# An audio block on eight cores: where the second chunk's exponentials, log sums and attention state are worked out

## The chip, the cores and the metric

One Trainium2 chip, a program on all 8 of its cores. Each core computes one sequence of the batch; the cores share nothing. The metric is the device time of the slowest core, in microseconds (us).

Engines are named as in the profile: PE is TensorE (PEld its weight loads), DVE VectorE, ACT ScalarE, POOL GpSimd, SP the engine that issues most DMAs.

## The reference

Per core the input is one sequence of 750 tokens by 128 features, f32. Three stages follow one another:

```python
# 1. token mixing
h = silu(conv1x1(x)); h = silu(conv3(h)); h = conv1x1(h)       # 128 -> 64 -> 64 -> 128
y = layer_norm(h + x)
y = layer_norm(ff2(gelu(ff1(y))) + y)
x = max over 3 neighbouring tokens                             # 748 tokens are left
# 2. decayed linear attention, 8 heads of 16
q, k, v = split(x @ qkv_w.T);  q = (elu(q) + 1) / 4;  k = elu(k) + 1
log_l = log(0.9 + 0.1 * sigmoid(x @ decay_w.T + decay_b))
c = clip(cumsum(log_l over tokens), -50, 50)
k = k * exp(-c);  q = q * exp(c)
num = q . cumsum(k v^T);  den = q . cumsum(k) + 1e-6
o = (num / den) @ out_w.T;  x = x + o * rsqrt(mean(o*o)) * scale
# 3. mixture of experts
f = layer_norm(x)
group = argmax(f @ group_gate);  e = f @ expert_gate (4 experts of that group)
p = softmax(e);  top 2 of p, divided by their sum
x = x + shared(f) + sum over the chosen experts of p_e * (swiglu(f) @ expert_e + bias_e)
```

The residual sums around stages 2 and 3 are part of the block (the tile `held` carries them).

## The kernel before

The 748 tokens are cut in two **chunks** of 384 and 364 tokens (`c` is 0 or 1), each of three tiles of 128. A chunk goes through 40 named **steps** (`STEPS`): `compress conv ln1 y ff1 ln2 z pool ln3 hn v qk ktm cum`, then attention `s0 s1 n0 s2 n1 t0 n2 t1 t2 at out`, then `res f gate h0 h1 h2 h3 shared cnt e0 .. e5`. Below, `f.0` is step f of chunk 0 and `h2.1` step h2 of chunk 1.

Each engine has its own generator of a chunk's steps, and a string of `ORDERS` says, written out by hand for each engine, which chunk's next step comes (`0`, `1`, or `w` for a piece of weight preparation). So every engine is an in-order queue of both chunks' steps, woven differently on each, and all waits are semaphores. The chunks meet in three places: the pooling at their border, the running log sum `cum`, and the attention state.

`keep_busy` (L367) puts **fills** into PE's queue: matmuls of 256 columns on a zero tile whose results nobody reads. `FILLS` holds how many stand ahead of which step of which chunk. Nothing tells PE to skip a fill: a fill costs nothing where PE would have waited, and its whole length where not.

The places that the change touches:

- **Log sums, step cum** (L514 to L529 on PE). Within a chunk the cumulative sum is a triangular matmul (L525) plus matmuls with ones (L527) that add each earlier tile's sum to the later tiles. Chunk 1 begins with three more of L527, one for each tile of chunk 0, each over all 24 columns. DVE clips the result (L976), ACT takes the exponential (L766), DVE scales v by it into `vd` (L979).
- **State** (L996 to L1003 on DVE, L567 to L578 on PE). After each tile but the last of chunk 1, DVE masks the product k^T v (L1000) and adds the state so far of the same chunk (L1003). The first tile of chunk 1 adds nothing. Step t (`turn`) multiplies q by the states: chunk 1 uses chunk 0's last state (L572) for each of its three tiles, and its own earlier state (L576) for tiles 1 and 2.
- **Softmax exponential, step gate on ACT** (L791 to L793). ACT waits for the logits, runs Exp, and then loads the table for Silu; steps h0 to h3 follow with a Silu each (L799). DVE uses the exponentials in h1 (L1096, L1097), then sums in h2 and weights `comb` in h3. Exp and Silu stand in different tables, so each change of function costs a table load.
- `mask` (L993) on DVE writes the masked scores of a tile, two halves; PE's `scores(j)` (L540) reuses the two banks and waits for the masks of tile j-1 before it.
- `hidden` on PE (L634, L635, L639): step h2 waits for the first product of DVE's L1080, h3 for the second.

Of the kernel before, what the change touches and what calls it, by code (L numbers as in the profile page):

```python
# [57 lines left out]
def _layout():  # L58
# [34 lines left out]
    PE="00w101010010100100010100100010110001010100111110010011001101000111101101110110111",  # L93
    ACT="00101001010100010010001100100101010100101111001001110001010010111110110111010111",
    DVE="010ww0010w101010ww0w00w1011000w010ww010111000w001110100111110001100100110111110110011100111",
    POOL="0001101000000ww01w1110100w1101w00ww0000111101110001w101011010100010111100011110010110111",
# [6 lines left out]
    dict(compress=14, y=9, ln2=3, z=3, pool=2, ln3=2, hn=14, v=3, ktm=6, cum=2, s0=1, f=24, gate=4, h0=1, cnt=3, e0=1),  # L103
    dict(y=18, ln2=1, pool=5, cum=1, out=4, f=11, gate=6, h0=1, e5=6),
# [21 lines left out]
def build(nc, wpack, wsplit, brow, bexp, x, out):  # L126
    with ExitStack() as ctx:
# [12 lines left out]
        def vec(name, p0=0, p1=D):  # L140
# [29 lines left out]
        cum = both("cum", [D, TILES, HEADS])  # L170
        ktm = both("k_tm", [D, TILES, D])
# [36 lines left out]
        w_first, w_next, w_rest, w_staged, b_in, pads, busy_ready, made, padded, folded_pe, folded, b_split, w_high, w_low, stored = (  # L208
            ctx.enter_context(nc.semaphore(n)) for n in (
                "w_first", "w_next", "w_rest", "w_staged", "b_in", "pads", "busy_ready", "made", "padded", "folded_pe", "folded", "b_split", "w_high", "w_low",  # L210
                "stored"))
# [47 lines left out]
        def state_steps(j):  # L259

            return 2 * j + 1
# [34 lines left out]
        def _(pool):  # L296
# [24 lines left out]
            def steps(c):  # L321
                s = {n: S[n][c] for n in SIGNALS}

                for name in STEPS:
                    if name in ("ln1", "ln2", "ln3"):
                        pool.wait_ge(s["var_ready"], int(name[2]))
                        TT(rstd[c][:, :], var[c][:, :], w("halfneg"), ALU.pow).then_inc(s["rstd_ready"], 1)  # L327
                    if name == "res":

                        pool.wait_ge(s["var_ready"], 4)  # L330
                        TT(rrms[c][:, :], ss[c][:, :], w("halfneg"), ALU.pow).then_inc(s["rstd_ready"], 1)
# [28 lines left out]
        def _(pe):  # L360
# [23 lines left out]
            def steps(c):  # L384
# [133 lines left out]
                if c:  # L518
                    pe.wait_ge(S["log_ready"][0], 1)
                earlier = [(0, j, 0) for j in range(TILES)] if c else []  # L520
                earlier += [(c, j, j + 1) for j in range(TILES - 1)]
                for n, (of, j, first) in enumerate(earlier):
                    if (of, j) == (c, 0):
                        pe.wait_ge(s["log_ready"], 1)
                        mm(place, w("tri"), logl[c][:, :, :], start=n == 0, stop=False, skip_group_check=True)  # L525
                    rows = rows_of(of, j)
                    last = mm(place[:, first:TILES, :], w("ones", p1=rows),  # L527
                              logl[of][0:rows, j, :].unsqueeze(1).broadcast_to([rows, TILES - first, HEADS]),
                              start=(of, j) == (0, 0) and c == 1, stop=(of, j) == (c, TILES - 2), skip_group_check=True)  # L529
# [14 lines left out]
                def attend(j):  # L544
# [5 lines left out]
                    else:  # L550
                        pe.wait_ge(s["num_copied"], j)
                        pe.wait_ge(s["state_ready"], max(1, state_steps(j - 1) - 1))
# [13 lines left out]
                def turn(j):  # L566
# [3 lines left out]
                    if c:  # L570
                        pe.wait_ge(S["state_ready"][0], state_steps(TILES - 1))
                        mm(place, q[c][:, tile(j)], state[TILES - 1][:, :], start=first, stop=False, skip_group_check=True)  # L572
                        first = False
                    if j:
                        pe.wait_ge(s["state_ready"], state_steps(j - 1))
# [117 lines left out]
        def _(act):  # L693
# [5 lines left out]
            def steps(c):  # L699
# [91 lines left out]
                act.wait_ge(s["route"], 2)  # L791
                A(rt[c][1][:, :, :, :], rt[c][0][:, :, :, :], ACT.Exp).then_inc(s["route_exp"], 1)
                nc.scalar.preload_act_table_set("silu_and_others")  # L793
                yield "gate"
                for u in range(4):
# [15 lines left out]
                    yield f"h{u}"  # L811
                yield "shared"
# [22 lines left out]
        def _(dve):  # L835
# [84 lines left out]
            def steps(c):  # L920
# [74 lines left out]
                def keep_state(j):  # L995
                    if keeps_state(c, j):  # L996
# [4 lines left out]
                        if j:  # L1001
                            dve.wait_ge(s["state_ready"], state_steps(j) - 1)
# [224 lines left out]
```

## Time and profile before

| | us |
|---|---|
| median of 3 runs | 103.97 (103.74 to 104.11) |
| the profiled execution: its own time | 104.12 |
| its span on the slowest core (core 6), first to last instruction | 102.3 |
| spans of the eight cores | 101.3 to 102.3 |
| PE busy | 96.6 (94%) |
| DVE, ACT, POOL busy | 62.4, 46.1, 35.9 |

Some 1.8 us of the time lie outside the span. A row of a timeline gives start, length, engine, line, what is written and read, and in brackets how long the engine stood idle before it and what released it. Matmuls overlap in a timeline, so their lengths can't be added; the chain of waits gives each piece the time that it adds, and its pieces can be.

### The profile page before, as it was taken

Reading aid. Unit: us, or ns where it says so; the run is one execution under the profiler, and the core shown is the slowest. Engines: PE = TensorE matmul, PEld = TensorE weight load, DVE = VectorE, ACT = ScalarE, POOL = GpSimd, SP = SyncE. Lnnn points to the kernel's source line nnn. Section 1 sums busy time; section 2 is a strip of 40 time slices with the busy share of each in tenths; the row PEclk is TensorE's granted clock in tenths of the full one; section 3 lists DMA queues with packets and bytes.
Section 4 is the critical chain, followed back from the end, with each engine's and each line's share of the span. In section 5 each row is a group of like instructions: output and inputs, shape, how many; then the busy total and the mean of one; then the engine's idle time right before and its main releaser. Section 6 shows DMA issues by size and latency. Waiting matters only on the chain.

```text
span 102.3 us, 1894 instructions; the slowest of 8 cores (101.3 to 102.3 us)
## 1 busy us (share of the span) xinstructions
PE 96.6 (94%) x688; PEld 79.2 (77%) x688; DVE 62.4 (61%) x202; ACT 46.1 (45%) x137; POOL 35.9 (35%) x60
## 2 busy tenths in 40 slices
PE   4999999999999999999999989999999999999960
PEld 4944779889859656787548979999899889888850
DVE  4603268690379878686596944994664697408281
ACT  5033579138774343572311049255079656133600
POOL 4700301404970077003023030333303297407780
PEclk9999999999999999999999999999999999999999
DMA  2989920000000000000000000000000000000011
GB/s 18 276 196 263 317 91 6 0 0 0 0 6 6 0 0 0 0 0 6 0 0 0 0 6 0 0 0 0 0 3 0 6 3 26 26 0 0 0 51 48
DMA packets 1750, 3.47 MB, mean 34 GB/s; under 512 B 205, under 2 KB 1483, under 8 KB 1613
## 3 DMA queue, kind: packets, MB, share of 16 engines
q1 hardware_dynamic: 1597, 3.25, 11.9%
q10 hardware_dynamic: 144, 0.11, 0.4%
q8 instruction: 5, 0.08, 0.4%
q14 instruction: 4, 0.03, 0.1%
HBM read 2.97 MB, written 0.38 MB: 33 GB/s over the span
## 4 chain that ended last, share of the span: by engine, by line
PE 88%; DVE 6%; ACT 1%; issue 1%; DVEq 0%
PE PS L367 17%; PE PS L540 7%; PE PS L683 5%; PE PS L685 5%; PE PS L684 5%; PE PS L402 4%; PE PS L561 3%; PE PS L634 3%; PE PS L635 3%; PE PS L639 3%; PE PS L391 3%; PE PS L653 3%; PE PS L580 2%; PE PS L424 2%; PE PS L408 2%; PE PS L555 2%
## 5 line engine op out<-in xcount | busy, mean ns | idle before, releaser
L367 PE MATMUL PS<-busy 128*128 128x256 f32 x145 | 24.5, 307 | 1.5 <-DVE busy L839 1.5
L367 PEld LDWEIGHTS PS<-busy 128*128 128x128 f32 x145 | 20.5, 203 | 2.2 <-DVE busy L839 1.5
L327 POOL TENSOR_TENSOR rstd<-var,weights 128x3 f32<-128x3 f32 x6 | 5.2, 866 | 23.0 <-ACT squares L706 23.0
L318 POOL TENSOR_TENSOR w_lo<-split_staged,w_hi 128x384 fp32r<-128x384 f32 x8 | 8.1, 1022 | 6.3 <-DVE w_hi L914 6.3
L826 ACT ACTIVATE scores<-PS,comb 128x128 f32<-128x128 f32 x20 | 5.7, 368 | 9.2 <-PE PS L685 9.2
L683 PE MATMUL PS<-w_hi,h_hi 128*128 128x512 f32 (+1 forms) x26 | 9.9, 379 | 0.0
L684 PE MATMUL PS<-w_lo,h_hi 128*128 128x512 f32 (+1 forms) x26 | 9.8, 377 | 0.0
L685 PE MATMUL PS<-w_hi,h_lo 128*128 128x512 f32 (+1 forms) x26 | 9.8, 377 | 0.0
L993 DVE TENSOR_TENSOR scores<-PS,weights 128x512 f32<-128x512 f32 x12 | 7.7, 686 | 2.0 <-PE PS L540 1.9
L1119 DVE SCALAR_TENSOR_TENSOR held<-PS,comb,held 128x128 f32<-128x128 f32 x12 | 4.1, 345 | 7.0 <-PE PS L685 6.9
L540 PE MATMUL PS<-q_own,k 64*128 64x512 f32 x24 | 7.6, 641 | 0.0
L926 DVE TENSOR_TENSOR normed<-PS,rstd 128x384 f32<-128x384 f32 x6 | 3.3, 554 | 5.3 <-POOL rstd L327 5.3
L706 ACT ACTIVATE squares<-PS 128x130 f32<-128x130 f32 x18 | 4.8, 275 | 3.3 <-PE PS L480 3.0
L347 POOL TENSOR_TENSOR scores<-scores 128x256 f32<-128x256 f32 x5 | 3.7, 735 | 5.6 <-ACT scores L826 5.6
L685 PEld LDWEIGHTS PS<-w_hi,h_lo 128*128 128x128 f32 x26 | 4.9, 188 | 1.0
L684 PEld LDWEIGHTS PS<-w_lo,h_hi 128*128 128x128 f32 x26 | 4.9, 188 | 0.8
L683 PEld LDWEIGHTS PS<-w_hi,h_hi 128*128 128x128 f32 x26 | 4.9, 188 | 0.8
L634 PE MATMUL PS<-f_hi,w_hi 128*128 128x384 f32 x16 | 5.5, 342 | 0.0
L635 PE MATMUL PS<-f_hi,w_lo 128*128 128x384 f32 x16 | 5.4, 336 | 0.0
L774 ACT ACTIVATE num<-PS 128x256 f32<-128x256 f32 x6 | 2.3, 380 | 5.1 <-PE PS L561 5.1
L337 POOL TENSOR_TENSOR f_lo<-f,f_hi 128x384 fp32r<-128x384 f32 x2 | 2.0, 1002 | 7.1 <-DVE f_hi L1062 7.1
L341 POOL TENSOR_TENSOR h_lo<-q_exp,h_hi 128x384 fp32r<-128x384 f32 x2 | 2.0, 1008 | 6.4 <-ACT h_hi L802 6.4
(203 smaller groups left out, 225.3 us busy)
## 6 DMA issues: line engine op xcount, KB each, us to landing
split_staged<-wsplit SPq DMA_DIRECT2D x1, 1536.0 KB, 11.0
weights<-wpack SPq DMA_DIRECT2D x1, 705.0 KB, 7.9
out<-held SPq DMA_DIRECT2D x4, 64.0 KB
x<-x_cm SPq DMA_DIRECT2D x1, 192.5 KB, 3.4
x<-x_cm SPq DMA_DIRECT2D x1, 183.5 KB, 4.3
weights<-wpack SPq DMA_DIRECT2D x1, 161.0 KB, 3.3
weights<-wpack ACTq DMA_DIRECT2D x1, 104.0 KB, 3.6
out<-held SPq DMA_DIRECT2D x1, 63.0 KB
```

What stands on the lines that cost most here:

```text
L318: TT(w_lo[:, cols], staged[:, cols], w_hi[:, cols].bitcast(F32), ALU.subtract).then_inc(w_low, 1)
L327: TT(rstd[c][:, :], var[c][:, :], w("halfneg"), ALU.pow).then_inc(s["rstd_ready"], 1)
L367: mm(PS[:, CB * c + FREE_BANK[name], 0:BUSY], busy[:, 0:D], busy[:, :], start=True, stop=True)
L540: mm(PS[:, B + 2 + r, :].rearrange("p (a n) -> p a n", a=GH), k[c][rows, tile(j)], q_own[c][rows, :, tile(j)], start=True, stop=True, tile ...
L634: mm(dst, part(name, 0, lo, hi), f_hi[c][:, :], start=True, stop=False)
L635: mm(dst, part(name, 1, lo, hi), f_hi[c][:, :], start=False, stop=False)
L683: mm(dst, hi, part("expert_out", 0, *cols), start=hh == 0, stop=False)
L684: mm(dst, hi, part("expert_out", 1, *cols), start=False, stop=False)
L685: last = mm(dst, lo, part("expert_out", 0, *cols), start=False, stop=hh == 1)
L706: last = A(junk[c][:, j, 0:width], bank(c, (2, 1, 3)[n], j * width, (j + 1) * width), ACT.Square, scale=D ** -0.5, accum_out=var[c][:, j:j ...
L826: last = A(prod[c][k % 2][:, e, :], bank(c, 1, e * D, (e + 1) * D), ACT.Identity, scale=comb[c][:, j, 1, e:e + 1])
L993: V.tensor_tensor(sm[c][j % 2][:, b, :, :], src, causal, ALU.mult).then_inc(s["masked"], 1)
```

## The change

1. **Exponentials of chunk 1 later.** On ACT the Exp of chunk 1 moves from step gate to behind its last Silu (after h3), and the explicit load of the Silu table in chunk 1 goes. On DVE the six small operations that use it move from h1, h2 and h3 to behind h3. Chunk 0 stays as it was.
2. **Carried log sum.** GpSimd adds the three tiles of chunk 0's logs into `logl_sum` (two operations of 8 columns), and chunk 1's step cum begins with one matmul with ones over 24 columns in place of three.
3. **Carried state.** Chunk 1's first state gets chunk 0's last one added on DVE, so that tiles 1 and 2 of chunk 1 need one matmul with a state where there were two.
4. **New orders and fills.** All four strings are new. The fills go from 92 to 96 in chunk 0 and from 53 to 36 in chunk 1, 145 to 132 in all; the largest moves are named in the prediction.

```diff
-    PE="00w101010010100100010100100010110001010100111110010011001101000111101101110110111",
+    PE="00w101010010101001001100001000110001010101110010100111001101000101111101111010111",
...
-    dict(compress=14, y=9, ln2=3, z=3, pool=2, ln3=2, hn=14, v=3, ktm=6, cum=2, s0=1, f=24, gate=4, h0=1, cnt=3, e0=1),
-    dict(y=18, ln2=1, pool=5, cum=1, out=4, f=11, gate=6, h0=1, e5=6),
+    dict(compress=12, conv=2, y=7, ln2=3, z=4, ln3=1, hn=16, v=1, cum=6, s0=1, at=3, f=30, cnt=6, e0=1, e1=3),
+    dict(ln1=1, y=13, ff1=1, ln2=1, pool=2, cum=1, out=4, f=9, e5=4),
...
-        def state_steps(j):
-
-            return 2 * j + 1
+        def state_steps(c, j):
+
+            return 2 * j + 1 + c
...
+                    if name == "ktm" and c == 0:
+
+                        pool.wait_ge(s["log_ready"], 1)
+                        last_rows = rows_of(0, TILES - 1)
+                        TT(logl_sum[:, :], logl[0][:, 0, :], logl[0][:, 1, :], ALU.add).then_inc(logl_summed, 1)
+                        pool.wait_ge(logl_summed, 1)
+                        TT(logl_sum[0:last_rows, :], logl_sum[0:last_rows, :], logl[0][0:last_rows, TILES - 1, :],
+                           ALU.add).then_inc(logl_summed, 1)
...
                 if c:
-                    pe.wait_ge(S["log_ready"][0], 1)
-                earlier = [(0, j, 0) for j in range(TILES)] if c else []
...
+                    pe.wait_ge(logl_summed, 2)
+                    mm(place, w("ones"), logl_sum[:, :].unsqueeze(1).broadcast_to([D, TILES, HEADS]), start=True,
+                       stop=False, skip_group_check=True)
...
-                    if c:
-                        pe.wait_ge(S["state_ready"][0], state_steps(TILES - 1))
+                    if c and j == 0:
+                        pe.wait_ge(S["state_ready"][0], state_steps(0, TILES - 1))
                         mm(place, q[c][:, tile(j)], state[TILES - 1][:, :], start=first, stop=False, skip_group_check=True)
...
-                        if j:
-                            dve.wait_ge(s["state_ready"], state_steps(j) - 1)
+                        if c and j == 0:
+                            dve.wait_ge(S["state_ready"][0], state_steps(0, TILES - 1))
+                        if c or j:
+                            dve.wait_ge(s["state_ready"], state_steps(c, j) - 1)
                             V.tensor_tensor(now, now, state[c * TILES + j - 1][:, :], ALU.add).then_inc(s["state_ready"], 1)
...
+                if c == 0:
+                    exponentials()
+                    nc.scalar.preload_act_table_set("silu_and_others")
                 yield "gate"
...
                     yield f"h{u}"
+                if c:
+                    exponentials()
                 yield "shared"
...
                 yield "h3"
+                if c:
+                    chosen_exp()
+                    chosen_sums()
+                    chosen_weights()
                 yield "shared"
```

Where the orders differ most for what follows. **PE, from the last rows before chunk 0's attention scores.** L480/L489 and L396/L405 on `h_1` are step ln3 of chunk 1, L540/L547 the scores. Before:

```order
L367 MATMUL PS<-busy 128x256 x5
L414 MATMUL PS<-brow_r,ones2 128x390
L367 MATMUL PS<-busy 128x256 x2
L525 MATMUL PS<-logl_0,weights 128x24
L527 MATMUL PS<-logl_0,weights 128x16
L527 MATMUL PS<-logl_0,weights 128x8
L367 MATMUL PS<-busy 128x256
L540 MATMUL PS<-q_own_0,k_0 128x512 x2
L480 MATMUL PS<-weights,h_1 128x130 x3
L396 MATMUL PS<-weights,h_1 128x128 x3
L540 MATMUL PS<-q_own_0,k_0 128x512 x2
```

and now:

```order
L376 MATMUL PS<-busy 128x256 x2
L423 MATMUL PS<-brow_r,ones2 128x390
L489 MATMUL PS<-weights,h_1 128x130 x3
L405 MATMUL PS<-weights,h_1 128x128 x3
L405 MATMUL PS<-weights,k_0 128x128 x3
L376 MATMUL PS<-busy 128x256 x6
L532 MATMUL PS<-logl_0,weights 128x24
L534 MATMUL PS<-logl_0,weights 128x16
L534 MATMUL PS<-logl_0,weights 128x8
L376 MATMUL PS<-busy 128x256
L547 MATMUL PS<-q_own_0,k_0 128x512 x4
L400 MATMUL PS<-weights,normed_1 128x128 x3
```

Step ln3 of chunk 1 stands ahead of the log sums, and the scores of tiles 0 and 1 follow each other with nothing between them.

**PE, around chunk 0's step f.** L391/L400 transposes `f_normed_0`, L555 and L561 (L562, L568) on chunk 1's tiles are n0 and n1, L572 with L580 is t0. Before:

```order
L540 MATMUL PS<-q_own_1,k_1 128x512 x2
L555 MATMUL PS<-vd_1,k_tm_1 128x136
L561 MATMUL PS<-scores_11,vd_1 32x128 x8
L572 MATMUL PS<-state_2,q_1 128x136
L580 MATMUL PS<-weights,num_10 128x68 x2
L367 MATMUL PS<-busy 128x256 x24
L391 MATMUL PS<-weights,f_normed_0 128x128 x3
L367 MATMUL PS<-busy 128x256 x4
L414 MATMUL PS<-brow_r,ones2 128x30
L615 MATMUL PS<-weights,f_0 128x10 x3
```

and now:

```order
L547 MATMUL PS<-q_own_1,k_1 128x512 x2
L376 MATMUL PS<-busy 128x256 x30
L400 MATMUL PS<-weights,f_normed_0 128x128 x3
L562 MATMUL PS<-vd_1,k_tm_1 128x136
L568 MATMUL PS<-scores_11,vd_1 32x128 x8
L423 MATMUL PS<-brow_r,ones2 128x30
L622 MATMUL PS<-weights,f_0 128x10 x3
L579 MATMUL PS<-state_2,q_1 128x136
L587 MATMUL PS<-weights,num_10 128x68 x2
L641 MATMUL PS<-f_hi_0,w_hi 128x384
```

Steps n1 and t0 of chunk 1 went from ahead of the fills to behind the transposes, the fills ahead of the transposes went from 24 to 30, and the four behind them went.

**ACT, from chunk 1's step f** (`f_1`) **to its log of counts.** `max2_1` and `n3_1` are written by the four Silus, `rt1_1` by the Exp. Before:

```order
L788 ACTIVATE f_1<-PS,weights 128x384
L792 ACT_TABLE_LOAD
L792 ACTIVATE rt1_1<-rt0_1 128x24
L793 ACT_TABLE_LOAD
L799 ACTIVATE max2_1<-PS 128x384
L799 ACTIVATE n3_1<-PS 128x384
L802 ACTIVATE h_hi_10<-q_exp_1 128x384
L799 ACTIVATE max2_1<-PS 128x384
L802 ACTIVATE h_hi_11<-k_exp_1 128x384
L808 ACTIVATE counts_1<-rt3_1 128x3x8 x2
L799 ACTIVATE n3_1<-PS 128x384
```

and now:

```order
L795 ACTIVATE f_1<-PS,weights 128x384
L839 ACTIVATE scores_00<-PS,comb_0 128x128 x4
L810 ACTIVATE max2_1<-PS 128x384
L810 ACTIVATE n3_1<-PS 128x384
L813 ACTIVATE h_hi_10<-q_exp_1 128x384
L810 ACTIVATE max2_1<-PS 128x384
L813 ACTIVATE h_hi_11<-k_exp_1 128x384
L819 ACTIVATE counts_1<-rt3_1 128x3x8 x2
L810 ACTIVATE n3_1<-PS 128x384
L800 ACT_TABLE_LOAD
L800 ACTIVATE rt1_1<-rt0_1 128x24
L827 ACTIVATE counts_cm_1<-PS 128x384
```

Both table loads ahead of the first Silu are gone, and one load and the Exp stand behind the last Silu, ahead of the copy of the transposed counts.

## Rows read from the trace of the kernel before

**Rows 1.** The page: busy time of each engine, and the chain's shares.

```profile
PE 96.6 (94%) x688; PEld 79.2 (77%) x688; DVE 62.4 (61%) x202; ACT 46.1 (45%) x137; POOL 35.9 (35%) x60
...
PE 88%; DVE 6%; ACT 1%; issue 1%; DVEq 0%
```

**Rows 2.** Core by core: a fast and the slowest one.

```profile
core 3: 101.3 us, clock 0.995
...
core 6: 102.3 us, clock 1.000
```

**Rows 3.** Timeline, core 6, start: fills, first weights, first matmuls.

```profile
1.52 3.36 PE L367 MATMUL PS<-busy 128*128 128x256 f32 x14 [1.52 <-DVE busy L839]
...
4.32 0.30 DVE L859 COPY twice<-weights 128x4 f32<-128x4 f32 x1 [0.41 <-DMA weights<-wpack]
...
4.80 0.90 PE L424 MATMUL PS<-x,weights 128*64 128x384 f32 x1
```

**Rows 4.** Chain of waits (start, time added, what), scores of chunk 0.

```profile
34.36 0.87 PE PS L480 x6
35.23 0.33 PE PS L396 x3
35.55 1.30 PE PS L540 x4
```

**Rows 5.** Timeline, DVE: both masks of chunk 0's tile 0.

```profile
34.39 1.29 DVE L993 TENSOR_TENSOR scores<-PS,weights 128x512 f32<-128x512 f32 x2
```

**Rows 6.** Chain of waits: carried log sums, and a carried state.

```profile
46.32 0.63 PE PS L527 x6
...
63.29 0.23 PE PS L572 x2
```

**Rows 7.** Chain of waits: from chunk 1's scores to chunk 0's gate.

```profile
52.54 1.10 PE PS L540 x4
53.64 0.43 PE PS L555 x2
54.07 0.57 PE PS L561 x16
54.65 0.43 PE PS L572 x2
55.07 0.40 PE PS L580 x4
55.47 2.92 PE PS L367 x24
58.39 0.34 PE PS L391 x3
...
59.48 0.84 PE PS L615 x6
```

**Rows 8.** Timeline, DVE: the three operations that write chunk 0's `f_normed`.

```profile
56.15 0.86 DVE L1047 TENSOR_SCALAR f_normed<-held,f_mv,f_rstd 128x128 f32<-128x128 f32 x3 [0.96 <-POOL f_rstd L334]
```

**Rows 9.** Timeline, chunk 1: table loads, the first Silu and its input (L639), step h2.

```profile
76.69 1.28 ACT L792 ACT_TABLE_LOAD   x1
...
78.27 1.28 ACT L793 ACT_TABLE_LOAD   x1
...
78.31 0.51 PE L639 MATMUL PS<-f_lo,w_hi 128*128 128x384 f32 x2
...
79.56 0.49 ACT L799 ACTIVATE max<-PS 128x384 f32<-128x384 f32 x1
...
81.10 0.34 PE L634 MATMUL PS<-f_hi,w_hi 128*128 128x384 f32 x1
```

**Rows 10.** Chain of waits: PE's last piece in it, DVE's first behind it.

```profile
96.51 0.25 PE PS L685
96.78 0.35 DVE held L1119
```

**Rows 11.** Timeline, POOL: an addition over 128 columns.

```profile
83.37 0.47 POOL L351 TENSOR_TENSOR scores<-scores 128x128 f32<-128x128 f32 x1
```

More of the change, by code:

```diff
@@ L92 @@
 ORDERS = dict(
-    PE="00w101010010100100010100100010110001010100111110010011001101000111101101110110111",
-    ACT="00101001010100010010001100100101010100101111001001110001010010111110110111010111",
-    DVE="010ww0010w101010ww0w00w1011000w010ww010111000w001110100111110001100100110111110110011100111",
-    POOL="0001101000000ww01w1110100w1101w00ww0000111101110001w101011010100010111100011110010110111",
+    PE="00w101010010101001001100001000110001010101110010100111001101000101111101111010111",
+    ACT="00101001011001100100000011001010011100001010110010101011101001011111011010110111",
+    DVE="w01w0001w0101100w10w0110w00001w10w0w01010001001ww110010101011011100011001111110110101011011",
+    POOL="0100110010111000www010110101001111w01000w10w01ww1101000001001010101111101000001011110111",
 )
@@ L170, in build @@
         cum = both("cum", [D, TILES, HEADS])
+        logl_sum = sb("logl_sum", [D, HEADS])
         ktm = both("k_tm", [D, TILES, D])
@@ L518, in steps @@
                 if c:
-                    pe.wait_ge(S["log_ready"][0], 1)
-                earlier = [(0, j, 0) for j in range(TILES)] if c else []
[L521 to L529, printed above, removed]
+                    pe.wait_ge(logl_summed, 2)
+                    mm(place, w("ones"), logl_sum[:, :].unsqueeze(1).broadcast_to([D, TILES, HEADS]), start=True,
+                       stop=False, skip_group_check=True)
+                pe.wait_ge(s["log_ready"], 1)
+                mm(place, w("tri"), logl[c][:, :, :], start=c == 0, stop=False, skip_group_check=True)
+                for j in range(TILES - 1):
+                    last = mm(place[:, j + 1:TILES, :], w("ones"),
+                              logl[c][:, j, :].unsqueeze(1).broadcast_to([TILE, TILES - 1 - j, HEADS]),
+                              start=False, stop=j == TILES - 2, skip_group_check=True)
                 last.then_inc(s["pe_cum"], 1)
@@ L551, in attend @@
                         pe.wait_ge(s["num_copied"], j)
-                        pe.wait_ge(s["state_ready"], max(1, state_steps(j - 1) - 1))
+                        pe.wait_ge(s["state_ready"], max(1, state_steps(c, j - 1) - 1))
                     if keeps_state(c, j):
@@ L790, in steps, with exponentials @@
                 yield "f"
-                act.wait_ge(s["route"], 2)
-                A(rt[c][1][:, :, :, :], rt[c][0][:, :, :, :], ACT.Exp).then_inc(s["route_exp"], 1)
-                nc.scalar.preload_act_table_set("silu_and_others")
+                def exponentials():
+                    act.wait_ge(s["route"], 2)
+                    A(rt[c][1][:, :, :, :], rt[c][0][:, :, :, :], ACT.Exp).then_inc(s["route_exp"], 1)
+                if c == 0:
+                    exponentials()
+                    nc.scalar.preload_act_table_set("silu_and_others")
                 yield "gate"
```

29 lines of the change are left out of this document (19 added, 10 removed).

## The prediction

> **What bounds the kernel now.** I read the busy shares first, then the chain of waits, then the timeline where the two orders part. PE is busy for 94% of the span and holds 88% of the chain that ended last [rows 1]: from its first fill to its last 512-column matmul at 96.76 the end is set by what stands in PE's queue, one piece after the other. Behind that lies a tail on DVE, which starts on its last regular unit at 96.78 [rows 10]; the change touches nothing in it. The cores run the same queue and differ by a shift that arises at the start: 101.3 us on core 3, 102.3 on core 6 [rows 2]. So the question is how much earlier PE reaches 96.76, and the sum is one of pieces removed from PE's queue, less new waits. A busy PE is not a useful PE: 145 of its matmuls are fills. A fill costs 2.92 / 24 = 0.12 us in the middle of the kernel [rows 7] and (4.80 - 1.52) / 14 = 0.23 at the start [rows 3], the pace of the 1.2 GHz level. A removed fill is a gain only if what PE waits for behind it is ready.
>
> **The start.** Chunk 0 has 12 fills ahead of its first matmul in place of 14, so that PE is free at 1.52 + 12 x 0.23 = 4.3 in place of 4.80; the first weights have just landed then (DVE wakes for them at 4.32, [rows 3]). The two moved passes would still run at the slow pace, and a late load of the second weights can take it all. I take 0.35 us, between 0 and 0.47.
>
> **Up to chunk 0's scores.** Between y and hn the fills change in many places, but each waits for a chain over ACT, POOL and DVE that is the same as before; only ln2 of chunk 1 now goes ahead of ln3 of chunk 0, some 0.4 us to chunk 0's cost, which fewer fills ahead of its log sums give back. I take 0, within 0.2 either way.
>
> **Scores of chunk 0 to the log sums of chunk 1.** Step ln3 of chunk 1, 0.87 + 0.33 = 1.20 us, lay between the scores of tile 0 and of tile 1 [rows 4]. It now stands where fills were, ahead of ktm and cum of chunk 0: 1.20 less from 34.36 on. But it covered a wait. The scores of tile 1 reuse the banks of tile 0, and the masks of tile 0 lie on DVE from 34.39 to 35.68 [rows 5]; the first half is free near 35.05. So PE now waits 0.7 us there, where it issued ln3. About 0.4 of that comes back at once, since the scores also held 1.30 where the same matmuls need 1.10 elsewhere [rows 4, 7], at two or three places: net +0.3. The carried log sums go from 0.63 us, three matmuls, to a third [rows 6]: -0.42. The two additions on POOL run 10 us earlier, right behind chunk 1's third rstd; they cost at most 0.47 each [rows 11], a wider addition, and at least nothing, and pieces of w_lo that are not needed before 59 stand behind them. On the path: 0. Sum: -1.20 + 0.30 - 0.42 = -1.3 at the end of cum of chunk 1. Three new fills ahead of the transposes of at (+0.37) then lie in PE's way, and the waits for masks in chunk 1's scores take back or give 0.1: the end of the third scores, 53.64 before [rows 7], comes 1.05 earlier, near 52.6.
>
> **Around chunk 0's step f.** Here the fills overshot. DVE has `f_normed` at 56.15 + 0.86 = 57.01 [rows 8], and PE, through n1, t0 and 24 fills, begins its transposes at 58.39 [rows 7]: 1.4 us late. Now n1 and t0 (0.43 + 0.57 + 0.43 + 0.40 = 1.83 us) stand behind the transposes. PE reaches them at 52.6 + 30 x 0.122 = 56.25. `f_normed` comes over DVE: the masks of tile 1 end 1.2 us earlier, and one state operation moved behind, so about 55.8. The transposes start 2.15 us earlier than 58.39, limited still by fills. Behind them 1.83 us of n1 and t0 come back, four fills go (-0.49), and the wait for f before the gate's matmuls at 59.48, 0.26 us, is covered by n1. In chunk 1's t1 and t2 the two matmuls with chunk 0's state go, 0.23 each [rows 6]: -0.46. From the third scores to the end of h3: +0.73 (six fills) - 0.49 - 0.26 - 0.46 = -0.48, with -1.05 before it -1.53. The state sum that replaces them is one DVE addition of some 0.3 us in a place where DVE has time before the fills end; if it delayed `f_normed` by its whole length, the 0.4 us by which that is early would hide it.
>
> **Experts and exponentials.** Chunk 0: cnt has three more fills and e1 three (+0.73), chunk 1's f two fewer, gate six, h0 one (-1.10): -0.37. Step e2 of chunk 0 moved ahead of chunk 1's gate and does not fill the time any more between h1 and h2 of chunk 1. That time was needed: two table loads of 1.28 us, the second after the logits, hold the first Silu until 79.56, though the first of the two matmuls that end its input, begun at 78.31, was through near 78.65, and h2 begins at 81.10 [rows 9]. With the Exp behind the Silus the first Silu can start 0.1 us after its input, and h2 follows h1 without a wait; h3 then waits some 0.4 us for the second product. So the moved Exp by itself earns what e2 had hidden, about nothing, but it lets e2 go where fills were: those six fewer fills are its gain. Its cost lies behind the last Silu: load and Exp, 1.28 + 0.2, stand ahead of ACT's copy of the counts, for which PE waits at the end of `shared`. By my times the copy is ready 0.4 us ahead of PE. The six operations on DVE end near 85.5 and DVE's products of e2 near 86.6, which PE's e4 of chunk 0 needs only at 88.2. Sum here: -0.37 + 0.4 = 0.0.
>
> **A rule against this.** The trace has the next Silu start 0.01 us behind a load of 1.28 (78.27 + 1.28 = 79.55 against 79.56, [rows 9]). The Trainium skill, "ScalarE: Activation LUTs", section "What ACT_TABLE_LOAD costs", counts about 1.38 us of drain on top for each switch to another set. By that rule the counts would come about 1.0 us too late behind the last Silu, and the sum would be 103.3; the row gives no such drain, and the sum goes by the row.
>
> **The sum.** -0.35 - 1.53 + 0.0 = -1.9 by the terms, of which I keep 1.85 (the h3 wait may be 0.05 longer). Against the profiled execution's own 104.12 this gives 102.3. That execution is 0.15 above the median of the three runs; by the median it would be 102.1, and I stay with 102.3 for waits that I have not seen.
>
> **Rivals.**
> - *The fills measured waits that stay.* Thirteen fewer fills need not be 13 x 0.12 = 1.6 us: where the data comes no earlier, PE idles instead. Then only the removed matmuls count, 0.42 + 0.46 = 0.88: 104.12 - 0.9 = 103.2. For it speaks that several counts fell with no shorter chain behind (y, ktm); against it, the 1.4 us of overshoot at f, which no chain asks for.
> - *The counts come late behind the moved Exp.* ACT finishes its last Silu of chunk 1 over 0.4 us later than I think, or the load holds it for longer than its row: PE waits in `shared`, up to 1.0 us. 103.3.
> - *Slower: PE's clock falls.* It was granted in full on core 6 [rows 2], with PE busy for 94%. The change opens 0.7 us of idleness at 34.4 and smaller gaps before it, with 13 fewer fills around. If PE fell to the 1.2 GHz level between 34 and 40, each us of its matmuls there would cost one more, as the fills at the start take 0.23 in place of 0.12. It turns the result from 1.85 us of such work on; 3 us of it give 102.3 + 3 = 105.3. The Trainium skill, "TensorE: Matmul & The Clock Gate", Part 1, says that idleness sends the clock to its lower level; by that rule this rival has its mechanism. The rows show a start at the slow pace and none later, in a queue that also has short waits.
> - *Nothing is won.* DVE's masks and products keep the chunks' chains where they were, and the start gives nothing: within 0.3% of before, 104.0.
>
> **How the numbers follow.** My forecast 102.3 (its own range 101.6 to 102.9): 0.76. Waits stay, 103.2: 0.12. Late counts, 103.3: 0.04. Clock, 105.3: 0.04. Nothing won, 104.0: 0.04. The range takes the forecast's own range and the next two, down to 101.5 where the start gives all and h3 does not wait, up to 103.4: some 0.88 by my cases, more than 0.8 since a queue of 80 steps followed is less sure than its terms. About 0.3% (0.3 us) is what a measurement of this kernel can tell from no change: faster by over that 0.90, within it 0.05, slower 0.05.
>
> **What would show it.** PE's transposes of chunk 0's `f_normed` near 56.2 less the start's shift, and limited by fills, not by DVE; a wait of 0.7 us in front of the second scores of chunk 0; the first Silu of chunk 1 within 0.2 us of its input; a wait under 0.5 us at h3 of chunk 1; PE's last 512-column matmul near 94.9, and the tail behind it as long as before. Transposes that wait for DVE, a wait ahead of the counts' matmuls, or matmuls at twice their length in the middle would make it wrong.

## The result and the profile after

The changed kernel takes 103.36 us (median of 7 runs; the kernel before beside it 104.07), ratio 0.992, 95% interval 0.990 to 0.995: some 0.8 us faster by the ratio, where 102.3 had been forecast. In some executions of half of these kernels, two of the seven of the changed one, one or two cores take several us more than the others; ratios leave such runs out. The profiled execution took 103.11 us, its slowest core, core 1, 101.3.

The page of the changed kernel, its shares and PE's granted clock in 40 slices; beneath, core by core, a fast and the slowest one:

```profile
PE 94.9 (94%) x667; PEld 76.9 (76%) x667; DVE 62.0 (61%) x203; ACT 44.6 (44%) x136; POOL 36.4 (36%) x62
...
PEclk9999999999999999999999999999999999999999
```

```profile
core 4: 100.0 us, clock 1.000
...
core 1: 101.3 us, clock 1.000
```

PE has 21 matmuls less and 1.7 us less busy time, with the clock granted in full [rows 1, 2]. So the pieces went, as the diff says, and the end moved by less than they.

The chain of waits of the changed kernel, core 1 (start, time added, what): first the start, then chunk 0's first and second scores, the carried log sums, the fills ahead of f, the carried states, and the end of PE's last piece.

```profile
5.95 0.73 PE PS L376 x2
...
33.54 1.11 PE PS L547 x4
34.65 0.68 DVE scores L1006
35.33 0.14 issue
35.47 1.63 PE PS L547 x4
...
46.38 0.18 PE PS L529 x2
...
53.66 3.78 PE PS L376 x30
57.44 0.33 PE PS L400 x3
...
62.34 0.57 PE PS L568 x16
62.92 0.43 PE PS L583 x2
...
63.74 0.28 PE PS L583 x2
...
95.99 0.03 issue
```

Against [rows 4] the second scores of chunk 0 start at 35.47, not 35.55, and last 1.63, not 1.30. Counted from the start of the first scores (33.30 before, 33.54 now) they end after 3.55 and 3.56 us: taking ln3 of chunk 1 out of PE's way, 1.20 us, gained nothing there. Chunk 1's third scores end at 53.66 against 53.64 [rows 7], where 52.6 had been forecast. The transposes of `f_normed` come 0.95 us earlier than before [rows 7], not 2.15. By stretches: up to the end of chunk 1's third scores 0.0; from there to the end of h3 of chunk 0 -0.63 (67.20 became 66.59, forecast -0.48); from there to PE's last piece (96.51 + 0.25 in [rows 10], now 95.99) -0.16.

DVE's timeline of the same core: the masks of chunk 0's first two tiles, and `f_normed`.

```profile
34.63 1.29 DVE L1006 TENSOR_TENSOR scores<-PS,weights 128x512 f32<-128x512 f32 x2 [0.22 <-PE PS L547]
...
36.60 1.29 DVE L1006 TENSOR_TENSOR scores<-PS,weights 128x512 f32<-128x512 f32 x2
...
55.83 0.86 DVE L1062 TENSOR_SCALAR f_normed<-held,f_mv,f_rstd 128x128 f32<-128x128 f32 x3 [0.35 <-POOL f_rstd L343]
```

The masks of the first tile stand where they stood [rows 5] to within the 0.24 us by which this core is later. `f_normed` is ready at 56.69; its transposes start at 57.44, behind 30 fills: the overshoot fell from 1.38 to 0.75 us, but is there.

ACT's timeline of chunk 1's silus, now ahead of the table load:

```profile
78.93 0.49 ACT L810 ACTIVATE max<-PS 128x384 f32<-128x384 f32 x1 [1.35 <-PE PS L646]
...
83.09 1.28 ACT L800 ACT_TABLE_LOAD   x1
84.39 0.22 ACT L800 ACTIVATE rt<-rt 128x24 f32<-128x24 f32 x1
84.52 0.47 ACT L827 ACTIVATE counts_cm<-PS 128x384 fp32r<-128x384 f32 x1
```

The first Silu starts 0.63 us earlier than in [rows 9], right behind its input; the load takes 1.28, the Exp follows 0.02 later, and the counts are ready at 84.99, before PE asks for them at 85.80. In this place the forecast held. The drain of 1.38 us that the Trainium skill counts ("ScalarE: Activation LUTs", "What ACT_TABLE_LOAD costs") is not in this row either.

### The profile page after: what moved, and what is told of

It is laid out like the page before. It is cut to its first block, busy times and chain, and to the rows that moved or that the text cites. A ratio compares the mean times of both kernels' runs of the same rounds, so it can differ in the third digit from the quotient of the medians.

```text
span 101.3 us, 1854 instructions; the slowest of 8 cores (100.0 to 101.3 us)
## 1 busy us (share of the span) xinstructions
PE 94.9 (94%) x667; PEld 76.9 (76%) x667; DVE 62.0 (61%) x203; ACT 44.6 (44%) x136; POOL 36.4 (36%) x62
## 4 chain that ended last, share of the span: by engine, by line
PE 86%; DVE 5%; ACT 3%; POOL 3%; issue 1%; DVEq 0%
PE PS L376 14%; PE PS L547 7%; PE PS L690 5%; PE PS L692 5%; PE PS L691 5%; PE PS L641 3%; PE PS L568 3%; PE PS L400 3%; PE PS L642 3%; PE PS L646 3%; PE PS L660 3%; PE PS L411 3%; POOL rstd L328 3%; PE PS L515 3%; PE PS L587 2%; PE PS L417 2%
## 5 line engine op out<-in xcount | busy, mean ns | idle before, releaser
L376 PE MATMUL PS<-busy 128*128 128x256 f32 x132 | 23.1, 311 | 1.5 <-DVE busy L852 1.5
L376 PEld LDWEIGHTS PS<-busy 128*128 128x128 f32 x132 | 19.0, 205 | 4.3 <-issue 2.2
L547 PE MATMUL PS<-q_own,k 64*128 64x512 f32 x24 | 7.7, 640 | 0.9 <-DVE scores L1006 0.9
L795 ACT ACTIVATE f<-PS,weights 128x384 f32<-128x384 f32 x2 | 1.3, 674 | 9.0 <-PE PS L400 9.0
L547 PEld LDWEIGHTS PS<-q_own,k 64*128 64x128 f32 x24 | 2.4, 184 | 2.8 <-issue 2.2
```

Source lines behind the costliest of these rows:

```text
L376: mm(PS[:, CB * c + FREE_BANK[name], 0:BUSY], busy[:, 0:D], busy[:, :], start=True, stop=True)
L547: mm(PS[:, B + 2 + r, :].rearrange("p (a n) -> p a n", a=GH), k[c][rows, tile(j)], q_own[c][rows, :, tile(j)], start=True, stop=True, tile ...
```

## The experiments

Each ratio is to the kernel before, run beside it on the same chip (104.04 to 104.08 us). Times are medians.

### Is the overshoot ahead of f pure cost?

The kernel before, one number changed:

```diff
-    dict(..., s0=1, f=24, gate=4, ...
+    dict(..., s0=1, f=13, gate=4, ...
```

> The kernel before with 13 fills in place of 24 ahead of chunk 0's step f, nothing else. Theory (overshoot is pure cost): the transposes of f_normed began at 58.39 though f_normed was ready at 57.01; 11 fills of 0.122 us are 1.34, and all of it comes off the end: near 102.8, ratio 0.987, transposes 44.6 - 1.3 = 43.3 us behind those of y. Rival (the fills only stood where PE would wait later, at gate or h0): under 0.3 us gained, ratio 0.997 or more.

Measured 103.04 us, ratio 0.989 (0.987 to 0.991): 1.0 of the 1.34 us, by one number, more than the whole change won. The chain of waits and DVE's timeline of this kernel, core 0:

```profile
55.77 1.60 PE PS L367 x13
57.37 0.56 PE PS L391 x3
```

```profile
56.46 0.86 DVE L1047 TENSOR_SCALAR f_normed<-held,f_mv,f_rstd 128x128 f32<-128x128 f32 x3 [0.96 <-POOL f_rstd L334]
```

`f_normed` is ready at 57.32 and PE starts at 57.37. What is lost of the 1.34 us is in the main that the three transposes take 0.56, not 0.34, when their data has just come. The fills now end 0.05 us behind it, so that fewer of them would gain next to nothing more. The forecast had named the overshoot, but as an argument against a rival, not as the largest thing still to be had.

### Did the reordering up to chunk 1's scores gain anything?

The changed kernel with the old orders and fills in front, all code parts new:

```diff
-    PE="00w101010010101001001100001000110001...
+    PE="00w101010010100100010100100010110001...
...
-    dict(compress=12, conv=2, y=7, ..., cum=6, s0=1, at=3, f=30, ...
+    dict(compress=14, y=9, ..., ktm=6, cum=2, s0=1, f=30, ...
...
```

> The changed kernel with the orders and fills of the kernel before from the start up to the third scores of chunk 1 (its ln3 again between the first and second scores of chunk 0, its POOL and DVE orders there too); the new matmul of the GpSimd sum, the folded state and the moved exponentials stay, and the new orders and fills behind that point. Theory (the reordering up to there won nothing, since the second scores of chunk 0 end 1.06 us behind DVE's second mask either way): the third scores of chunk 1 end within 0.3 us of where they end in the changed kernel, counted from the transposes of y (40.5 us before, 40.1 to 40.7 after), and the time is that of the changed kernel within 0.3 us. The prediction's account (ln3 in front of ktm is worth 0.9 us net): 0.6 to 1.0 us slower than the changed kernel, near 104.2.

Measured 103.25 us, ratio 0.992 (0.991 to 0.994): the changed kernel's time. (The distances of 40.5 in the expectation should have read 40.0, by 53.64 - 13.60.) The chain of its slowest core, core 7:

```profile
33.19 1.06 PE PS L547 x4
34.24 0.87 PE PS L489 x6
35.11 0.33 PE PS L405 x3
35.44 1.37 PE PS L547 x4
```

With ln3 back in between, the second scores end 3.62 us after the first began; without it, 3.56. All orders and fills of the front part together are worth nothing. What the change gained lies behind that point or in its code parts.

### What do the matmul parts give alone?

The kernel before with only the GpSimd sum (the POOL, PE and semaphore lines of the diff):

```diff
+                        TT(logl_sum[:, :], logl[0][:, 0, :], logl[0][:, 1, :], ALU.add).then_inc(logl_summed, 1)
...
-                    pe.wait_ge(S["log_ready"][0], 1)
+                    pe.wait_ge(logl_summed, 2)
+                    mm(place, w("ones"), logl_sum[:, :].unsqueeze(1).broadcast_to([D, TILES, HEADS]), start=True, ...
```

> The kernel before with the carried log sums as one matmul of a GpSimd sum, nothing else. The prediction's account: three matmuls of 0.63 us become one of 0.2, and all 0.42 us come off the end: 103.65, ratio 0.996. Theory formed from the two traces: what PE does behind them, the transposes of at, waits for DVE's at, which in the kernel before is ready at 47.31 against 47.60 (their start), so that at most 0.29 us are gained there: 0.1 to 0.3, and 24 fills stay as they are. Both are small beside the rival that POOL's two additions delay something: 104.2 or more.

Measured 104.14 us, ratio 1.001 (0.999 to 1.002): nothing. Its chain of waits, core 7:

```profile
46.59 0.57 DVE at L1026
47.15 0.04 issue
47.20 0.55 PE PS L599 x3
```

The chain has left PE: the transposes of at start the moment DVE's `at` is there, and take 0.55 us where they took 0.38 behind other matmuls (at 47.60 before). The 0.42 us that the forecast took off for shorter log sums became a wait and longer transposes.

The kernel before with only the state fold:

```diff
-                    if c:
-                        pe.wait_ge(S["state_ready"][0], state_steps(TILES - 1))
+                    if c and j == 0:
+                        pe.wait_ge(S["state_ready"][0], state_steps(0, TILES - 1))
...
+                        if c and j == 0:
+                            dve.wait_ge(S["state_ready"][0], state_steps(0, TILES - 1))
-                        if j:
+                        if c or j:
```

> The kernel before with chunk 0's state added once into chunk 1's states on DVE, nothing else. The prediction's account: two matmuls of 0.23 us less, -0.46: 103.6. Theory from the two traces: t1 and t2 of chunk 1 took 1.77 us and take 1.50, since the state matmul that is left needs its own fixed time: -0.27, near 103.8, ratio 0.9974. Rival (the added DVE operation delays something that PE waits for): 104.1 or more.

Measured 103.81 us, ratio 0.9974 (0.996 to 0.999): -0.27, not -0.46. Its chain of waits, core 2:

```profile
63.51 0.23 PE PS L576 x2
...
64.14 0.28 PE PS L576 x2
...
66.95 0.52 PE PS L592 x3
```

The expectation has the right number, but not for its reason: the state matmul that is left takes 0.23 and 0.28 us, as the first of each pair did before, so each tile saves 0.23. From chunk 1's third scores (end 53.86 here, 53.64 before) to the end of h3 of chunk 0 it takes 13.09 us, not 13.56: -0.47, as forecast. Then the transposes of chunk 1's `at` (L592), which took 0.33 us behind other matmuls, have come level with DVE (`at` is ready at 66.87) and take 0.52: 0.19 goes back there. In the changed kernel the first state matmul takes 0.43 (62.92 above), but there it stands right behind the 16 matmuls of n2 (L568). It took 0.43 behind such a group before too (54.65 in [rows 7]), folded or not. The added addition on DVE shows no cost.

### Is the whole overshoot there for the taking?

The changed kernel with fewer fills:

```diff
-    dict(..., at=3, f=30, cnt=6, ...), dict(..., f=9, ...)
+    dict(..., at=3, f=24, cnt=1, ...), dict(..., f=3, ...)
```

> The changed kernel with 24 fills in place of 30 ahead of chunk 0's f, 1 in place of 6 ahead of its cnt, and 3 in place of 9 ahead of chunk 1's f: 17 fills less. Theory (they overshoot what PE waits for by 0.75, 0.7 and 0.8 us and nothing behind them waits): 0.73 + 0.61 + 0.73 = 2.1 us less at most, 1.6 expected, near 101.8, ratio to before 0.978. Rival (the waits move to h0, the counts or e4 of chunk 0): under 0.7 us, 102.8 or more.

The best run is 101.93 us, near the 101.8 expected, and seven cores of the profiled one span 98.3 to 99.9, against 100.0 to 101.3 of the changed kernel. But the median is 103.81: of six runs three lie near 103.8 and two above 107. Core by core:

```profile
core 3: 99.1 us, clock 0.997
core 4: 102.0 us, clock 0.967
```

PE of core 4 in stretches of 1 us (sum and busy time, then the granted clock), beside core 3 over 30 to 45:

```profile
34.00:35.00 1.00, 0.35 (x1) 1.00 0.00 0
35.00:36.00 1.00, 1.00 (x3) 0.64 0.00 0
...
41.00:42.00 1.00, 1.00 (x4) 0.50 0.08 16
42.00:43.00 1.00, 1.00 (x18) 0.95 0.00 0
```

```profile
30.00:45.00 15.00, 14.13 (x122) 1.00 0.01 2
```

PE idles for 0.87 us ahead of the second scores of chunk 0, the wait that the change opened. Behind it core 4 works at the 1.2 GHz level (granted clock 0.50) from about 35.3 to 42.1 and loses 3 us; core 3 has the same wait and keeps its clock. This is the slower rival of the prediction, in its place and nearly at its price, in some cores of some runs. The three runs near 103.8 each have one core at a mean clock of 0.967 and a span of 102.0, and one of the two above 107 has two cores at 0.981. The longest core of these two runs, 105.9 and 106.5 us, is at 1.000 in the mean, so the fall does not explain it; before_f13, without the wait, has such a run too (108.99), and what makes it stays open. The changed kernel has the wait at the second scores too, 0.9 us, and is the same up to chunk 0's f; it showed no such stretch in the execution profiled.

### Is it the wait, or the missing fills?

Two kernels tell these apart. First the trimmed kernel with 6 fills put into that wait, in a bank that is free there:

```diff
-    dict(ln1=1, ...
+    dict(mid=6, ln1=1, ...
...
                 for name in ATTN_STEPS:
                     keep_busy(c, name)
+                    if c == 0 and name == "s1":
+                        keep_busy(1, "mid")
```

> The trimmed_after kernel with 6 fills put into PE's wait ahead of the second scores of chunk 0, and nothing else. Theory (the fall of the clock to 0.50 from 35 to 42 is made by the idle 0.87 us there): no core shows it any more, the second scores end where they did (the data of the second mask comes at the same time), and the time is that of the undisturbed trimmed_after, 101.9, within 0.3 in all runs. Rival (the clock falls for another reason, such as fewer fills overall): cores at 0.50 between 35 and 42 as before, 103.8 in most runs.

Measured 101.57 us (101.35 to 101.82), ratio 0.976 (0.974 to 0.978). PE, 1-us stretches of core 3 of this kernel:

```profile
34.00:35.00 1.00, 1.00 (x8) 1.00 0.00 0
```

Each of the eight cores is at 1.00 from 30 to 45. Second, the old front, in which ln3 covers the wait, with the same trimmed numbers:

```diff
-    dict(..., s0=1, f=30, cnt=6, ...), dict(..., f=9, ...)
+    dict(..., s0=1, f=24, cnt=1, ...), dict(..., f=3, ...)
```

> The old_front kernel (old orders and fills up to chunk 1's third scores, ln3 of chunk 1 between the first and second scores of chunk 0) with 24 fills in place of 30 ahead of chunk 0's f, 1 in place of 6 ahead of cnt, 3 in place of 9 ahead of chunk 1's f. In old_front the transposes behind them start 0.74, 1.1 and 0.83 us after their data. Theory (fills past the data are pure cost, and the clock stays at full since no long wait stands ahead of the second scores of chunk 0): 103.25 - 1.6 = 101.6, ratio 0.977, no core with a stretch of granted clock 0.50 at 35 to 42. Rival (it was the 17 fills themselves that kept the clock): stretches of 0.50 as in trimmed_after, and 103 to 104 in most runs.

Measured 101.89 us (101.54 to 101.93), ratio 0.978 (0.976 to 0.980). Both have the 17 fills less and keep the clock. These two ran on another chip than trimmed_after. On that kernel's own chip the same line shows: of its six runs and the six of old_code_new_orders (below), which has the open wait as well, nine have a core at 0.981 or less, while in the 12 runs of before_f13 and old_front, with ln3 in the wait, no core is below 0.995. So the wait makes the fall possible, and 6 fills in it, which move nothing (the second scores start 1.96 us behind the first ones, 35.26 - 33.30, against 1.93 in the changed kernel), took it away in all five runs. trim_filled_wait is, with no_conv_fills below, the fastest kernel of this study, 1.7 us faster than the changed one by the two ratios.

### What the early half of the scores is worth

I had read 3.55 us in both kernels as: a pair of scores ends about 1.06 us behind the second mask, since its two halves run side by side. That pair with one wait, on top of trim_filled_wait:

```diff
+                    if j:
+                        pe.wait_ge(s["masked"], RG * j)
                     for r in range(RG):
                         rows = slice(r * ROWG, (r + 1) * ROWG)
-                        if j:
-                            pe.wait_ge(s["masked"], RG * (j - 1) + r + 1)
```

> trim_filled_wait with one wait for both masks of the tile before, ahead of the first half of each pair of scores matmuls, where each half waited for its own mask. Theory (the two halves, on row groups of 64, run side by side when they are issued together, so that a pair ends about 1.06 us behind the second mask either way): the second scores of chunk 0 begin 0.6 us later (near 35.9) and end at most 0.1 later, and the time stays within 0.2 us of 101.57. The prediction's account (each half takes its own 0.53 us, one after the other, so that an early first half is worth its length): each of the four later scores steps ends 0.3 to 0.5 us later, and the time is 0.5 to 1.5 us longer.

Measured 102.47 us, ratio 0.985 (0.982 to 0.988): 0.9 us slower than its base. Its chain of waits, core 1 (the second block), beneath that of its base, core 3 (the first):

```profile
33.30 1.06 PE PS L547 x4
34.35 0.91 PE PS L376 x6
35.26 1.59 PE PS L547 x4
```

```profile
33.49 1.11 PE PS L547 x4
34.60 1.28 DVE scores L1008 x2
36.01 1.15 PE PS L547 x4
37.16 1.28 DVE scores L1008 x2
```

The first half of the expectation came true: begun 0.6 us later relative to the first scores, the pair ends only 0.12 later (3.67 against 3.55), so the halves do overlap. The conclusion for the total was wrong. DVE begins its next mask with the first half: the second tile's masks start at 36.35 in the base, at 37.15 here. Now PE and DVE take turns, 1.15 + 1.28 = 2.43 us for a tile and 0.14 of hand-over. This also shows what bounds the second scores: not PE's queue, but the loop of scores on PE and masks on DVE over the same two banks. A delay of the masks costs time; a piece taken from PE's queue ahead of the second scores gains none.

### The exponentials

The kernel before with chunk 1's exponentials behind its silus and nothing else:

```diff
...
-                act.wait_ge(s["route"], 2)
-                A(rt[c][1][:, :, :, :], rt[c][0][:, :, :, :], ACT.Exp).then_inc(s["route_exp"], 1)
-                nc.scalar.preload_act_table_set("silu_and_others")
+                if c == 0:
+                    exponentials()
+                    nc.scalar.preload_act_table_set("silu_and_others")
...
+                if c:
+                    exponentials()
                 yield "shared"
...
```

> The kernel before with chunk 1's exponentials behind its silus on ACT and DVE, nothing else (e2 of chunk 0 stays between h1 and h2 of chunk 1, six gate fills stay). The prediction's account: by itself it earns about nothing, since e2 covered the wait: 103.9 to 104.2, with h2 not waiting and a wait of at most 0.4 us at h3 or at the counts. Rival (e2 had not covered all of it, or the tail depended on it): 0.3 us or more faster, 103.7 or less. Rival (the load behind the last Silu makes the counts late by the skill's drain of 1.38 us, the Trainium skill, ScalarE: Activation LUTs, What ACT_TABLE_LOAD costs): near 105.

Measured 104.38 us, ratio 1.003 (1.002 to 1.005): slower by 0.3. ACT's timeline, core 3:

```profile
83.98 1.28 ACT L793 ACT_TABLE_LOAD   x1
...
85.41 1.13 ACT L832 ACTIVATE scores<-PS,comb 128x128 f32<-128x128 f32 x4
86.41 0.51 ACT L820 ACTIVATE counts_cm<-PS 128x384 fp32r<-128x384 f32 x1
```

In the old order four products of ACT stand between the Exp and the counts, and the waits of the page have PE 0.3 us behind `counts_cm`. In the changed order the products stand behind the counts. So the move is a loss by itself. That the reorder on ACT is what it needs is read from the two traces; no run moves these products alone.

And the other way round, trim_filled_wait with the exponentials back in their old place (DVE's six operations too, not shown), the step orders kept:

```diff
-                if c == 0:
-                    exponentials()
-                    nc.scalar.preload_act_table_set("silu_and_others")
+                exponentials()
+                nc.scalar.preload_act_table_set("silu_and_others")
...
-                if c:
-                    exponentials()
...
```

> trim_filled_wait with chunk 1's exponentials and their table loads back ahead of its silus (and DVE's six operations back in h1 to h3), order and fills unchanged, so that e2 of chunk 0 does not cover them. Theory (the first Silu is held 1.1 to 1.3 us, PE has nothing between h1 and h2, and the two later waits of 0.2 and 0.25 us go): the wait ahead of h2 is 1.2 to 1.5 us, and cores at full clock take 0.8 to 1.2 us longer, 102.4 to 102.8. If a wait of that length lets the clock fall there on some core, as in old_code_new_orders, that core takes 2 to 3 us more on top. Rival (the exponentials' place makes no difference to PE): 101.6.

Measured 103.44 us, ratio 0.995 (0.992 to 0.998), 1.9 slower than its base; in the traces the end of h3 of chunk 1 comes 1.43 us later (82.31 against 80.88). PE's longest wait behind the start in this kernel (total, times, longest):

```profile
PE PS L643 <- DVE q_exp L1094: 1.4, 1, 1.4
```

The wait ahead of h2 is what the theory said, and more of it reached the end than the 0.8 to 1.2 us expected. The execution profiled took 103.03 us, the shortest of twelve, and its base's 101.57: 1.46 us, which the 1.43 account for. Why most of the other executions are longer than 103.03 stays open. Last, all at once, the kernel before with the changed orders and fills:

```diff
-    PE="00w101010010100100010100100010110001...
+    PE="00w101010010101001001100001000110001...
...
```

> The kernel before (three matmuls for the carried log sums, carried state as a matmul in each tile, exponentials of chunk 1 ahead of its silus) with all orders and fills of the changed kernel. Theory: log sums +0.42, state +0.27 on PE's path, and the first Silu of chunk 1 held behind the exponentials and two table loads by about 1.0 us with no e2 of chunk 0 behind h1 to cover it: near 103.4 + 1.7 = 105.1, slower than before. Rival (the orders carry the gain and the code parts are hidden): within 0.3 us of the changed kernel.

Six cores of the profiled run span 103.0 to 103.5 us and a seventh 103.9, some 2.5 more than the changed kernel's 100.0 to 101.3, against 1.7 expected. The median of the runs is 111.76. In five of the six one or two cores have a mean clock of 0.950 to 0.981, but only in two of them is such a core the longest; in the other four the longest core, at 107.0 to 110.0 us, is at 0.996 or above, and no trace shows why. Core 1 of the profiled run, 2-us stretches around the wait ahead of h2:

```profile
86.00:88.00 2.00, 0.76 (x4) 1.00 0.00 0
88.00:90.00 2.00, 1.97 (x9) 0.72 0.03 8
90.00:92.00 2.00, 2.00 (x6) 0.50 0.02 4
```

This core falls to 0.50 twice, from about 37.7 to 44.5 behind the wait at the scores and here behind 1.5 us of idleness. The falls are not all of its 110.0 us. Against core 0 (103.3) it is 1.9 us late before its first scores (35.22 against 33.32): its first weights came 0.7 us later, and its first matmuls ran at the slow pace for longer. The first fall adds 3.1 us, the second the rest, 1.7. So orders and code parts belong together: the moved exponentials alone made the kernel before 0.3 us slower, the orders and fills without the three code parts some 1.6 (103.9 against 102.3 for the longest core with its clock).

### The start

trim_filled_wait without the two fills ahead of chunk 0's conv:

```diff
-    dict(compress=12, conv=2, y=7, ...
+    dict(compress=12, y=7, ...
```

> trim_filled_wait without the two fills ahead of chunk 0's conv, nothing else. In the changed kernel those two run at the slow pace and take 0.73 us, while ACT's first silu ends at 6.93 and the conv's matmuls start at 7.76. Theory (the fills overshoot, and ate what the two fills fewer in compress had won): conv starts 0.4 to 0.7 us earlier, the transposes of y on the slowest cores 0.2 to 0.5 earlier, time 101.2 to 101.4. Rival (the cores' shift at the start is set by the second weights' load and by when TensorE's pace rises, not by fills): the same time within 0.15 us.

Measured 101.56 us, ratio 0.976 (0.974 to 0.979): no change. The base has 101.57. The chain of core 6, one of the two slowest:

```profile
5.94 1.60 PE PS L411 x6
7.53 0.49 PE PS L446 x4
```

The six matmuls of L411 now start at 5.94 and take 1.60 us. On the slowest core of the base, core 3, they took 0.79 behind two slow fills (0.73): both reach the conv at 7.53. In the timelines L411 takes 1.52 and 1.67 us on the two slowest cores and 0.94 to 1.02 on the six others; on core 3 the conv starts at 6.95. So what is put there runs at the slow pace until a moment that differs from core to core, and the last cores to speed up set the time. The pace is read from these lengths; the granted clock reads 1.00 there. The two fills were harmless, but the forecast's 0.35 us for two fills fewer was not there either.

## Why the prediction was wrong

- **What bounds the kernel**: "the end is set by what stands in PE's queue". This is where the error began. A chain that runs on PE for 88% shows who ran, not that shortening it helps; in chunk 0's scores PE and DVE were tied, and ln3, though on the chain, only filled a wait.
- **Scores of chunk 0 to log sums** is the step that failed: forecast -1.3, and -1.05 with the fills behind them; measured 0.0 from the first scores to the end of the second, and -0.2 to the end of chunk 1's third ones (20.34 us before, 20.12 now). Its term of +0.3 for the mask wait was mis-sized: it is +1.20, the whole of ln3. I had seen the idle 0.7 us (0.87 measured), but counted the pair of scores as shorter behind it; it got longer, 1.63. The scores' loop with the masks, shown by halves_together, was never written down. The -0.42 for log sums is nothing alone (log_sum_alone): `at` on DVE was ready at 47.31 before (its operation began at 46.75 and took 0.56), only 0.29 us ahead of its use at 47.60, and the transposes that then wait for it take 0.17 longer.
- **The start**, -0.35: not there. Transposes of y began at 13.60 on core 6 before and 13.62 on core 1 now; no_conv_fills shows that fills a little behind them trade against slow matmuls. No run changes the two fills ahead of the first matmul alone.
- **Up to chunk 0's scores**, 0: +0.2, at its edge.
- **Around f**: forecast -0.48 between the third scores and h3, measured -0.63. The state fold's -0.46 was right up to there (state_fold_alone, -0.47); what it did not count is the 0.19 us behind it, in the transposes of `at`, and the 0.2 that the first state matmul takes more behind n2. The transposes of `f_normed` came limited by fills, as said, but 1.2 us later than said (57.44, not 56.25), since the third scores had gained nothing.
- **Experts and exponentials**, 0.0: measured -0.16; the first Silu as said, and the counts ready 0.8 us ahead of PE, where 0.4 was said. The load carries no drain here.
- **Rivals**: "the fills measured waits that stay", 103.2, is nearest by its number but not by its cause: 17 of the fills at f, cnt and f of chunk 1 were overshoot and worth, by the ratios, 1.5 us (old_front_trim against old_front) to 1.7 (trim_filled_wait against the changed kernel) with the clock kept. The falling clock was real, in trimmed_after and old_code_new_orders; I had given it 0.04 as a mean effect, and it is one of chance, core by core.
- In sum, between the two profiled executions: start 0.0 for -0.35, up to the scores +0.2 for 0, scores -0.2 for -1.05, f -0.63 for -0.48, experts -0.16 for 0.0, that is -0.77 at PE's last piece; DVE's tail was 0.25 shorter on this core, which makes 1.0. Between the medians it is 0.7. That 103.36 still lies within the stated 101.5 to 103.4 is no merit of the sum: that end of the range was held for waits that stay.

## What to carry to other kernels

Before counting a piece removed from the bounding engine as a gain, look at what its neighbours on that engine wait for: where two engines hand banks back and forth, write the loop down (here 1.15 on PE and 1.28 on DVE), and a piece beside it costs nothing as long as it fits into the wait, so taking it away gains nothing. Compare each row of fills with the moment its data is ready; that difference, not the count, is what can be won, and it was the largest gain here. And a piece saved just ahead of such a moment gives some 0.2 us back, since what follows then waits for its data. Where a change opens an idle stretch near 0.9 us on TensorE, fill it even though nothing waits for it, and look at all cores of several runs before you trust one trace.

## What was not expected of the hardware

- An idle stretch of 0.87 us on PE let the granted clock fall to 0.50 for 6 to 7 us on single cores (core 4 of trimmed_after, 35.3 to 42.1), while other cores with the same idle stretch stayed at 1.00. With the stretch filled no core fell. A wait of 1.4 us ahead of h2 left all eight cores of the profiled exps_back at 0.999 or above in the mean; one of 1.5 us took core 1 of old_code_new_orders down, and not its other cores. The Trainium skill, "TensorE: Matmul & The Clock Gate", Part 1, has idleness send the clock down. In these rows each fall does follow an idle stretch, but only on some of the cores that had one.
- Three transposes that have just been released by another engine take longer than the same ones in a row: 0.56 against 0.34 (before_f13), 0.55 against 0.38 (log_sum_alone), 0.52 against 0.33 (state_fold_alone). A state matmul takes 0.43 us right behind the 16 matmuls of an n step and 0.23 behind those of a hidden step, with nothing to wait for in either place.
- Two scores matmuls on row groups of 64 overlap when both are ready: four of them take 1.06 to 1.15 us, spread over a mask 1.59 to 1.63.
